# Attention on three engines: exponentials, copies, statistics and projection chunks in another order within a slot

## The diff under test

Only the order of instructions on three engines changes; the instructions are the same. On ScalarE the four exponentials come first, and the copies of transposes 0 and 1 behind them, and the copy of transpose 2 goes behind the chunks. On VectorE the two reciprocals and four of the five steps of the normalisation's statistics come straight behind the masks, and the low parts of transposes 0 and 1 behind the second reciprocal; the low part of transpose 2 goes behind the chunks. On TensorE transposes 2 and 3 and products 2 and 3 follow all chunks of the slot.

```diff
@@ ScalarE, slot(h)
-                    next_exps(0)
+                    for n in range(4):
+                        next_exps(n)
                     pT_first(h, 0)
-                    next_exps(1)
                     pT_first(h, 1)
-                    next_exps(2)
                     chunk("k", 0)
                     chunk("q", 1)
-                    pT_first(h, 2)
-                    next_exps(3)
                     chunk("v", 0)
                     chunk("x0", 1)
                     chunk("x1", 1)
+                    pT_first(h, 2)
                     pT_first(h, 3)
@@ VectorE, slot(h)
                             mask_scores(j + 1, a, n)
-                    pT_rest(h, 0)
                     if exists(j + 1):
                         recip(j + 1, a, 0)
+                    norm_steps(j, a, 0, 1, 2, 3)
+                    if exists(j + 1):
+                        recip(j + 1, a, 1)
+                    pT_rest(h, 0)
                     pT_rest(h, 1)
-                    norm_steps(j, a, 0, 1)
                     chunk("k", 0)
                     chunk("q", 1)
-                    pT_rest(h, 2)
-                    if exists(j + 1):
-                        recip(j + 1, a, 1)
-                    norm_steps(j, a, 2, 3)
                     chunk("v", 0)
                     chunk("x0", 1)
                     chunk("x1", 1)
                     norm_steps(j, a, 4)
+                    pT_rest(h, 2)
                     pT_rest(h, 3)
@@ TensorE, slot(h)
                     chunk("q", 1)
-                    transpose(h, 2)
-                    times_values(h - 1, 2)
                     chunk("v", 0)
                     chunk("x0", 1)
                     chunk("x1", 1)
+                    transpose(h, 2)
                     transpose(h, 3)
+                    times_values(h - 1, 2)
                     times_values(h - 1, 3)
```

## The computation

```python
def attention(h, adj, Wq, Wk, Wv, Wo, bo):      # layers 0 and 3; layer 1 also normalises h first and has 8 heads
    q, k, v = (split_heads(h @ W) for W in (Wq, Wk, Wv))
    sim = einsum('bhid,bhjd->bhij', q, k) * scale
    sim = where(adj[:, None], sim, -finfo.max)
    attn = softmax(sim, axis=-1)
    out = einsum('bhij,bhjd->bhid', attn, v)
    return merge_heads(out) @ Wo + bo
```

## Where the time went without the edit

| | PE | DVE (VectorE) | ACT (ScalarE) | POOL (GpSimd) |
|---|---|---|---|---|
| busy over the span, us | 3609.2 (96%) | 2642.5 (71%) | 2544.9 (68%) | 2241.8 (60%) |
| busy in 600 to 1640 us, layer 1 | 1029.4 | 851.2 | 908.8 | 781.7 |

### Profiler output for the unedited kernel

How to read it: one execution, slowest core, us unless ns; L and a number is a source line. 1 busy time by engine, 2 the same in 40 slices (tenths; PEclk the granted TensorE clock), 3 DMA queues, 4 the chain that set the end, 5 groups by cost and what they waited for, 6 DMA issues and landing times. The chain is left out here.

```text
span 3748.0 us, 62253 instructions
## 1 busy us (share of the span) xinstructions
PE 3609.2 (96%) x21300; PEld 2953.2 (79%) x21300; DVE 2642.5 (71%) x6295; ACT 2544.9 (68%) x5277; POOL 2241.8 (60%) x2318
## 2 busy tenths in 40 slices
PE   7999999999999999979999999999999996999998
PEld 5877788887887878767888888888888885788886
DVE  7888888888788887845555555555555553888886
ACT  6888888888888888854444444444444442888887
POOL 7777788778777787732443334334334332877875
PEclk9999999999999999989999999999999998999999
DMA  2111110010000100020000000000000001111111
GB/s 66 58 56 63 64 55 22 26 35 26 30 26 26 35 26 28 30 71 28 15 26 21 29 20 20 20 20 20 21 20 20 20 12 52 43 49 52 60 54 35
DMA packets 144176, 131.44 MB, mean 35 GB/s; under 512 B 6416, under 2 KB 142736, under 8 KB 143888
## 3 DMA queue, kind: packets, MB, share of 16 engines
q1 hardware_dynamic: 143888, 127.56, 10.5%
HBM read 93.99 MB, written 33.55 MB: 34 GB/s over the span
## 5 line engine op out<-in xcount | busy, mean ns | idle before, releaser
L498 POOL TENSOR_SCALAR L_probs<-L_probs,L_row_recip 128x512 f32<-128x512 f32 x1024 | 699.6, 698 | 301.1 <-DVE L_row_recip L744 295.2
L1381 POOL TENSOR_TENSOR L_a<-L_a_full,L_a 128x512 fp32r<-128x512 f32 x256 | 338.9, 1324 | 793.0 <-ACT L_a_full L1430 792.9
L599 ACT ACTIVATE L_probs<-L_probs,L_row_shift 128x512 f32<-128x512 f32 x1024 | 738.2, 721 | 72.5 <-DVE L_row_shift L735 71.4
L757 DVE TENSOR_TENSOR L_pT<-L_pT_ps,L_pT 128x512 fp32r<-128x512 f32 x1024 | 700.5, 684 | 71.6 <-ACT L_pT L614 58.9
L614 ACT ACTIVATE L_pT<-L_pT_ps 128x512 fp32r<-128x512 f32 x1024 | 609.9, 596 | 157.9 <-PE L_pT_ps L935 151.8
L952 PE MATMUL L_oT_ps<-L_pT,L_v_sb 128*128 128x512 f32 x2048 | 668.1, 428 | 7.6 <-ACT L_oT_part L584 7.6
L735 DVE CUSTOM_DVE_ANT_0 L_probs<-L_scores_ps,L_mask 128x512 f32<-128x512 f32 x1024 | 650.4, 686 | 1.4
L1428 ACT ACTIVATE L_a<-L_a_full 128x512 fp32r<-128x512 f32 x256 | 161.8, 632 | 689.1 <-DVE L_a_full L1557 688.9
L935 PE MATMUL L_pT_ps<-L_ident,L_probs 128*128 128x128 f32 x4096 | 588.5, 276 | 7.5 <-POOL L_probs L498 7.5
L935 PEld LDWEIGHTS L_pT_ps<-L_ident,L_probs 128*128 128x128 f32 x4096 | 468.1, 141 | 142.2 <-issue 74.0
L915 PE MATMUL L_scores_ps<-L_kT,L_qT 64*128 64x512 f32 x3072 | 439.1, 412 | 23.5 <-DVE L_hT L683 10.3
(11 more groups left out here) (151 smaller groups left out, 5976.1 us busy)
## 6 DMA issues: line engine op xcount, KB each, us to landing
L_x_sb<-x SPq DMA_DIRECT2D x64, 512.0 KB, 3.9
L_res<-x SPq DMA_DIRECT2D x64, 512.0 KB, 3.8
x<-L_res SPq DMA_DIRECT2D x48, 512.0 KB, 3.5
L_adj_sb<-adj SPq DMA_DIRECT2D x48, 256.0 KB, 2.9
out<-L_res SPq DMA_DIRECT2D x16, 512.0 KB, 3.8
L_adj_sb<-adj_t SPq DMA_DIRECT2D x16, 256.0 KB, 4.0
L_probs<-L_qkv SPq DMA_DIRECT2D x2, 768.0 KB, 6.8
L_later_stage<-L_qkv SPq DMA_DIRECT2D x8, 192.0 KB, 2.6
```

Of the source, the lines that this page charges most:

```text
L498: nc.gpsimd.tensor_scalar(part, part, row_recip[:, h % 4, q:q + 1], 1.0, ALU.mult, ALU.mult,).then_inc(probs_ready, 1)
L599: nc.scalar.activation(part, part, ACT.Exp, bias=row_shift[:, h % 4, q:q + 1], scale=-1.0, accum_out=row_sum[:, h % 4, q:q + 1],).then_inc ...
L757: nc.vector.tensor_tensor(pT[LO][:, i % RING], pT_ps[:, i % BANKS], exact(pT[HI][:, i % RING]), ALU.subtract).then_inc(pT_lo, 1)
L1381: nc.gpsimd.tensor_tensor(a_sb[LO][:, t], a_full[:, t], exact(a_sb[HI][:, t]), ALU.subtract).then_inc(tanh_lo, 1)
```

## Measured

The edit hardly moved the run time (+0.47%).

The changed kernel takes 3768.22 us (median of five; 3764.32 to 3768.22) against 3749.17 us for the kernel before (median of five too): a ratio of 1.0047, with a 95% interval of 1.0032 to 1.0062. It is 0.5% slower. The instructions are the same, 62253, and the mean granted TensorE clock is 0.989 against 0.988.

The account below looks back on a forecast made before the run. The prediction took TensorE to bound the attention layers. Its terms, 20 + 13 - 22, gave 11 us faster, with 3738 us as the likeliest case, between 3705 and 3775 us.

Parts of the forecast that it names:

- the wait for the last projection chunk: Attention layers: second half of next scores no longer waits for VectorE to read that chunk; gain about 20 us.
- issuing transposes and products in twos: TensorE, 256 slots: four steps take 1.86 us against 1.91 us, 0.05 us less per slot; gain about 13 us.
- lost in slots that have a query chunk alone: Eight-head layer: transpose 3 needs transpose 0's bank, stalling TensorE 0.7 us in 32 slots; loss about 22 us.
- the serial chain: VectorE and ScalarE, every slot: masks, exponentials, copy, six subtractions take 7.7 us, fitting an ordinary slot of 8.16 us.
- The strongest way to the other side: Chain another 0.5 us longer: VectorE and ScalarE pace some 200 slots at 0.3 us each; about 3795 us.

## Looking back

### Why the prediction was wrong

The forecast was 3738 us, faster; the kernel took 3768 us, slower. The sum had three terms: 20 us gained from the wait for the last projection chunk, 13 us gained by issuing transposes and products in twos, 22 us lost in slots that have a query chunk alone. Slot by slot, the traces show 14 us, about 1 us and 30.5 us in their place. All three terms were off in the same direction.

- **The main cause of the loss: the four exponentials and the second reciprocal stand ahead of the first transposed tile on ScalarE and VectorE, and that tile's PSUM bank is what transpose 3 needs.** In the 31 slots of the eight-head layer that have a query chunk alone, transpose 3 stands still for about 0.6 us, and the slots take 7.59 us instead of 6.80 us: 24.5 us. Six more short slots add 6 us. With the first tile handled behind the first exponential and the masks again, and nothing else changed, TensorE's wait for low parts fell from 30.4 to 2.8 us and the kernel took 3741 us, 27 us less than the changed one and 10 us less than the one before. With only its copy on ScalarE put back it took 3774 us, with only its subtraction on VectorE put back 3843 us, and the wait stayed at 32.7 and 30.5 us: the bank is held by whichever of the two engines is last, and both were put off.

- **The mechanism of the loss was foreseen and its size in one slot was right, its reach was not.** The stall was forecast at 0.7 us in 32 slots, all in the eight-head layer; it cost 0.79 us in 31 slots there, and in six more short slots, four with a query alone in the other two attention layers and two with k and v alone, it cost 0.8 to 1.4 us each. The prediction took the stall as the only cost of the serial chain, arguing that an ordinary slot with 8.16 us has room for 7.7 us. Exponentials, reciprocals and statistics first, without the move of the chunks, cost 37 us (3788 against 3751 us): the low parts of query and last chunk come later as well, and the scores wait for them. In that kernel the last chunk held TensorE for 32.1 us instead of 20.3 us. The changed kernel is 41 us above the kernel with the chunks alone moved (3768 against 3727 us); the first tile's place accounts for 27 of them, and the other 14 lie between the kernel with that tile early and the one with the chunks alone. These 14 us show in the query-only slots: in the former the scores wait 18.8 us for the query's low part, and these slots take 7.22 us instead of 6.77 us. Which of the exponentials, the reciprocals and the statistics holds the query's low part there wasn't parted any further.

- **The gain of the chunks was real, but its price and its extent were both wrong.** The 20 us are the idle time that the list of waits shows; the 44 slots in which it lay took 32.5 us more than 44 slots without a wait (392.0 us against 44 times 8.17 us). The change was to remove the wait, and it removed 14.3 us of the 32.5: in 28 of these slots no wait is listed any more, and still they take 8.5 us on average instead of 8.17 us. That the term of 20 us came near the 24.5 us that the chunks gain when they alone are moved (3726.66 us) is luck: there, too, the eight-head layer keeps its wait, 7.8 us by the list.

- **The term for work in twos was the largest single miss.** It took 0.05 us a slot from two places of the timeline whose surroundings differ. In the changed kernel transposes 2, 3 and products 2, 3 take 1.90 us in an undisturbed slot, as against 1.91 us before, and an even slot without a wait takes 8.15 to 8.19 us in both. The slots that have no wait became shorter by about 1 us in all. Without that term the sum of the prediction would have been 2 us slower, no change.

- **The statistics do not hold the bank.** They were a possible reason for it. Put behind the low parts again they left TensorE's wait for low parts in place (39.8 us) and made the kernel 3829 us: in front they fill time in which VectorE waits for ScalarE anyway.

The strongest way to the other side that the prediction named, a chain on ScalarE and VectorE that sets the pace of some 200 slots, with 3795 us, didn't come about: even slots without a wait kept their 8.15 to 8.19 us. The chain bound only where a slot is short, and beside that in the slots where a late low part meets a waiting scores matmul.

The Trainium skill, page "PSUM — Partial Sum Buffer", section "Engine vs sequencer instructions", states that the queues of ScalarE and VectorE are strictly first in, first out. The runs agree: with the subtraction of the first tile moved ahead on VectorE alone, the engine stood 212.2 us between 600 and 1640 us behind ScalarE's copies, against 55.7 us in the changed kernel, with ready statistics further back in its list.

### What to carry to other kernels

A buffer comes free at the last of its readers, on whichever engine that stands; before an engine's list is regrouped, walk each buffer of the ring from its producer over every reader back to the producer, and do it for the shortest slot, where the least time lies between two uses. Parts of a change that only share a slot should be timed apart: here moving the chunks alone gains 24.5 us and putting exponentials, reciprocals and statistics first loses 37 us, and the first alone would have been the better kernel. Give no credit for a difference of hundredths of a microsecond between two places of one timeline until it is seen in two kernels.

### What was not expected of the hardware

A listed wait of TensorE costs more than its length. In the kernel before, a wait between the two halves of the scores made an even slot longer by the listed idle time and about 0.3 us more, whatever its length: 8.64 us with 0.20 us listed, 8.91 us with 0.45 us, 9.07 us with 0.62 us and 9.40 us with 0.94 us, against 8.17 us without a wait. A part of the cost is therefore there before the list shows any idle time: in the changed kernel 28 such slots list none and take 8.5 us on average. A wait of 0.63 us in front of transpose 3 lengthened its slot by 0.79 us. The records of neighbouring matmuls overlap, and idle time is counted only from the end of a record, which may explain a part of it; no run parts this. The time from the start of one slot to the start of the next shows what the list leaves out. The busy share of TensorE hides it: 96% of the span before and after the change, and 95% in the kernel that takes 3829 us. The Trainium skill, page "Trainium Kernel Development and Optimization", section "Performance Expectations", calls matmul busy time a bad metric for how close a kernel is to roofline, because matmuls are pipelined. These rows agree as far as they go: the share moves by one percentage point while the time moves by 2%.
